# Stage 1 of an eight-core layer pair: six buffers for the weight maxima, and merged products moved from tile 0 into the turn to tile 1

### What does this kernel compute?

```
# x: 2048 x 1024 on each core
x = x + LN(minGRU(LN(x) @ Wz, LN(x) @ Wh)) * gamma + beta + LN(x)
                                   # k = LN(x) @ Wz, h = scan over positions
x = x + qat_lora(gelu(qat_lora(LN(x), W_fc)), W_proj)
                                   # W_fc, W_proj: scale = max|w| / 127, rounded; plus a rank 16 term
x = x + RWKV(LN(x), Wk, Wv, Wr, Wo)
x = x + tanh(LN(x) @ W @ aux1 @ aux2 + bias)
```

### What does the change do?

- The maxima chunks get six buffers for chunks 0 to 23 (two more in the second half of tile 2's X) and four from then on. Six chunks are loaded ahead of tile 1's X, where four were loaded behind it.
- The loads of the merged products' operands are issued at step 5 of tile 0, where they were at step 2; the second half of W1 goes with them, into the first half of tile 2's X, and no longer waits for merged product 15.
- The merged products run four a step, from step 10 of tile 0 to step 3 of tile 1; they ran two or three a step from step 7 of tile 0 to step 6 of tile 1.
- Tile 2's X is loaded at step 4 of tile 1, behind chunk 23's reduction and the last merged product; it was at step 12 of tile 0.
- The statistics of tile 1's norm move two steps later; rounding starts at step 6 of tile 1 where it was step 8, 12 quarters fall into tile 1 where it was 8, and the FFN groups allowed in tile 1 begin earlier. GpSimd rounds ahead of the normalization in a step, and its first casts (the gate weights) wait for half of tile 0's X, not for all of it. Two more of the last products of the first FFN tile lie ahead of the tail.

```diff
 HALF = (slice(0, 4), slice(4, 8))
-LN1_AT = {0: {1: range(0, 4), 2: range(4, 8)}, 1: {3: range(0, 4), 4: range(4, 8)}, 2: {5: range(0, 4), 6: range(4, 8)}}
-ROW1_AT = {0: 3, 1: 5, 2: 7}
-NORM1_AT = {0: {4: (0,), 5: (1,), 6: (2,), 7: (3,)}, 1: {6: (0,), 7: (1,), 8: (2,), 9: (3,)}, 2: {8: (0, 1), 9: (2,), 10: (3,)}}
+LN1_AT = {0: {3: range(0, 4), 4: range(4, 8)}, 1: {5: range(0, 4), 6: range(4, 8)}, 2: {5: range(0, 4), 6: range(4, 8)}}
+ROW1_AT = {0: 5, 1: 7, 2: 7}
+NORM1_AT = {0: {6: (0,), 7: (1,), 8: (2,), 9: (3,)}, 1: {7: (0,), 8: (1,), 9: (2,), 10: (3,)},
+            2: {7: (0,), 8: (1,), 9: (2,), 10: (3,)}}
 HS_LATE = {6: range(0, 4), 7: range(4, 7)}
 HS_SOON = {3: range(0, 2), 4: range(2, 4), 5: range(4, 5), 6: range(5, 6), 7: range(6, 7)}
-HS_AT = {0: HS_SOON, 1: HS_LATE, 2: {7: range(0, 7)}, 3: HS_SOON}
-COMP = {0: (0, 0, 0, 0, 0, 0, 0, 2, 3, 3, 3, 3, 2, 2), 1: (2, 2, 2, 2, 2, 2, 2, 0, 0, 0, 0, 0, 0, 0)}
-FILL = {0: (0, 1, 1, 2, 2, 2, 2, 2, 3, 2, 2, 2, 2, 1), 1: (3, 3, 3, 2, 2, 2, 3, 2, 3, 2, 2, 3, 2, 2),
+HS_AT = {0: HS_LATE, 1: {7: range(0, 7)}, 2: {7: range(0, 7)}, 3: HS_SOON}
+COMP = {0: (0, 0, 0, 0, 0, 0, 0, 0, 0, 0, 4, 4, 4, 4), 1: (4, 4, 4, 4, 0, 0, 0, 0, 0, 0, 0, 0, 0, 0)}
+FILL = {0: (1, 2, 2, 2, 2, 2, 2, 2, 2, 2, 2, 2, 2, 2), 1: (3, 3, 3, 3, 2, 2, 2, 2, 2, 2, 2, 2, 2, 1),
         2: (2, 2, 2, 0, 0, 0, 0, 0, 0, 0, 0, 0, 0, 0)}
-QUANT = {1: (0, 0, 0, 0, 0, 0, 0, 0, 1, 1, 1, 1, 2, 2), 2: (1, 1, 1, 2, 2, 2, 2, 2, 2, 2, 2, 2, 2, 2),
-         3: (2, 2, 2, 2, 2, 2, 2, 2, 3, 2, 3, 2, 3, 2)}
-FFCAP = {1: (0,) * 12 + (2, 2), 2: (1,) * 8 + (3,) * 6, 3: (1, 2) * 4 + (3,) * 6}
+QUANT = {1: (0, 0, 0, 0, 0, 0, 1, 1, 1, 1, 2, 2, 2, 2), 2: (1, 1, 1, 1, 0, 2, 2, 2, 2, 2, 2, 2, 2, 2),
+         3: (2, 2, 2, 2, 2, 2, 2, 2, 2, 2, 2, 2, 2, 2)}
+FFCAP = {1: (0,) * 9 + (1, 1, 1, 2, 2), 2: (1, 1, 1, 1, 1, 1, 1, 1, 2, 2, 2, 3, 3, 3), 3: (1, 2) * 4 + (3,) * 6}
 POST_Q, POST_F = 2, 3
...
     return (r // 16) * 8 + 4 * w + (r % 16) // 4, r % 4
+MAX_SIX = 24
+def max_buf(c):
+    return c % 6 if c < MAX_SIX else (c - MAX_SIX) % 4
 def quant_buf(n):
...
     X = [at("X%d" % t, t * 16 * KB, [P, KT, N], F32) for t in range(NT)]
-    MB = [at("MB%d" % i, (48 + 4 * i) * KB, [P, D], F32) for i in range(4)]
+    MB = [at("MB%d" % i, (48 + 4 * i if i < 4 else 24 + 4 * i) * KB, [P, D], F32) for i in range(6)]
     WZb = at("WZB", oW, [P, 2, KT, N], BF16)
     A1b = at("A1B", oQS, [P, KT, D], BF16)
-    W1b = [at("W1B%d" % i, o, [P, KT, N], BF16) for i, o in enumerate((oLO, oFP))]
+    W1b = [at("W1B%d" % i, o, [P, KT, N], BF16) for i, o in enumerate((oLO, 32 * KB))]
     A2b = at("A2B", oFP + 8 * KB, [P, KT, D], BF16)
...
     L1S = [ev("l1_w_out%d" % i, 16) for i in range(10)]
-    MBD = [ev("max_in%d" % i, 16) for i in range(4)]
+    MBD = [ev("max_in%d" % i, 16) for i in range(6)]
     QBD = [ev("quant_in%d" % i, 16) for i in range(4)]
...
                 lora(n)
-                if n > 57:
+                if n > 59:
                     pr(0, 1, n - 58)
...
         def reduce(c):
-            vw.wait_ge(*MBD[c % 4].at(c))
+            vw.wait_ge(*MBD[max_buf(c)].at(c))
             vw.wait_ge(*CONST.at())
                 vw.wait_ge(*MXALL.at("fc"))
-            ve.tensor_reduce(MX[:, col:col + 1], MB[c % 4][:], AX.X, OP.max, apply_absolute_value=True).then_inc(RED.mark(c), 1)
+            ve.tensor_reduce(MX[:, col:col + 1], MB[max_buf(c)][:], AX.X, OP.max, apply_absolute_value=True).then_inc(RED.mark(c), 1)
             if col == 31:
...
                         late.append((hf, num))
+        pr_add(0, 1, 0)
+        pr_add(0, 1, 1)
         quant(56)
         quant(59)
-        pr_add(0, 1, 0)
         x1_scale(NT - 1)
-        for m in range(1, 5):
-            quant(59 + m)
+        for m in range(2, 6):
+            quant(58 + m)
             pr_add(0, 1, m)
-        for m in range(5, KT):
+        for m in range(6, KT):
             pr_add(0, 1, m)
...
             ge.tensor_scalar(QB[b][:], QB[b][:], QS[:, o + 1:o + 2], MAGIC, OP.mult, OP.add).then_inc(QR.mark(n), 1)
-        gw.wait_ge(*XIN[0, 1].at())
+        gw.wait_ge(*XIN[0, 0].at())
         for h in range(2):
...
             for s in range(STEPS):
-                if (t, s) == (0, 2):
+                if (t, s) == (0, 5):
                     gw.wait_ge(*RED.at(nfill - 1))
                     cast(W1D[0], W1b[0][:], W1T[0])
+                    cast(W1D[1], W1b[1][:], W1T[1])
                 for _ in range(COMP.get(t, NO)[s]):
                     ncomp += 1
-                    if ncomp == 16:
-                        gw.wait_ge(*PC.at(15))
-                        cast(W1D[1], W1b[1][:], W1T[1])
                     if ncomp == 24:
...
                         max_one("fc" if nfill == 32 else "pr")
+                for n in quant_at[t, s]:
+                    quant_round(n)
                 for j in NORM1_AT.get(t, {}).get(s, ()):
                     norm1(t + 1, j)
-                for n in quant_at[t, s]:
-                    quant_round(n)
         for s in range(post):
...
             j, u = max_of(c)
-            if c >= 4:
-                yw.wait_ge(*RED.at(c - 4))
-            sy.dma_start(out=MB[c % 4][:], in_=WQ[j, :, u * D:(u + 1) * D]).then_inc(MBD[c % 4].mark(c), 16)
+            b = max_buf(c)
+            before = [p for p in range(c) if max_buf(p) == b]
+            if before:
+                yw.wait_ge(*RED.at(before[-1]))
+            sy.dma_start(out=MB[b][:], in_=WQ[j, :, u * D:(u + 1) * D]).then_inc(MBD[b].mark(c), 16)
         def quant_load(n):
...
         yw.wait_ge(*WHD[0].at())
+        for c in range(6):
+            max_load(c)
         x_half(1, 0)
         x_half(1, 1)
-        for c in range(4):
-            max_load(c)
-        nload, ncomp, nquant = 4, 0, 0
+        nload, nfill, nquant = 6, 0, 0
         for t in range(NT + 1):
             for s in range(STEPS if t < NT else post):
-                for _ in range(FILL.get(t, NO)[s] if t < NT else 0):
-                    if nload < 64:
-                        max_load(nload)
-                        nload += 1
-                if (t, s) == (0, 12):
+                nfill += FILL.get(t, NO)[s] if t < NT else 0
+                ahead = 6 if nfill < MAX_SIX - 6 else 4
+                while nload < min(64, nfill + ahead):
+                    max_load(nload)
+                    nload += 1
+                if (t, s) == (1, 4):
+                    yw.wait_ge(*RED.at(MAX_SIX - 1))
+                    yw.wait_ge(*PC.at(31))
                     x_half(2, 0)
                     x_half(2, 1)
-                for _ in range(COMP.get(t, NO)[s] if t < NT else 0):
-                    ncomp += 1
-                    if ncomp == 32:
-                        yw.wait_ge(*CE.at(31))
-                        for h in range(2):
-                            sy.dma_start(out=WCD[h], in_=WCe[:, :, h * N:(h + 1) * N]).then_inc(WCO.mark(h), 16)
+                if (t, s) == (1, 5):
+                    yw.wait_ge(*CE.at(31))
+                    for h in range(2):
+                        sy.dma_start(out=WCD[h], in_=WCe[:, :, h * N:(h + 1) * N]).then_inc(WCO.mark(h), 16)
                 if 0 < t < NT - 1 and s == 12:
...
                         nquant += 1
-                if (t, s) == (1, 5):
+                if (t, s) == (1, 2):
                     quant_load(0)
```

### Where does the old version spend its time?

One profiled execution on the slowest core, in us unless ns is written; L12 is line 12 of the kernel. 1 busy time (PEld: TensorE's weight loads), 2 busy tenths in 40 slices (PEclk: granted clock), 3 DMA queues, 4 the chain that ended last, 5 costly groups with the idle time before them and its releaser, 6 DMA issues.

```text
span 1287.2 us, 15246 instructions; the slowest of 8 cores (1270.1 to 1287.2 us)
## 1 busy us (share of the span) xinstructions
PE 1072.7 (83%) x4592; PEld 443.3 (34%) x4592; DVE 874.5 (68%) x1256; ACT 591.3 (46%) x890; POOL 178.5 (14%) x133
## 2 busy tenths in 40 slices
PE   3756997267877898899999999999999989968875
PEld 0212332012323333344434444444444434423322
DVE  5587758686738777839785429796339792398974
ACT  3533646265774275445345433346433345233442
POOL 0090004512274332210000000000000000000000
PEclk8877998578978898899999999999999999988998
DMA  8996695677724765886897544451554443014411
GB/s 149 236 206 175 170 229 179 177 240 235 245 82 158 243 199 170 274 185 213 203 222 228 197 173 189 142 183 68 194 201 168 154 166 129 35 58 142 161 66 65
DMA packets 45711, 222.30 MB, mean 173 GB/s; under 512 B 4544, under 2 KB 6720, under 8 KB 32576
## 3 DMA queue, kind: packets, MB, share of 16 engines
q1 hardware_dynamic: 38800, 193.02, 45.2%
q0 software_dynamic: 6832, 28.31, 11.9%
HBM read 202.44 MB, written 38.80 MB: 187 GB/s over the span
## 4 chain that ended last, share of the span: by engine, by line
PE 51%; DVE 17%; DMA 14%; issue 10%; ACT 5%; POOL 2%; DVEq 0%; SPq 0%; ACTq 0%; POOLq 0%
PE PS L479 14%; PE PS L495 13%; PE PS L578 4%; DMA MB<-WQ 4%; PE PS L406 3%; PE PS L430 3%; DMA QB<-WQ 3%; PE PS L411 3%; PE PS L523 3%; PE PS L551 3%; DVE ALF L954 2%; DMA LW<-KVR 2%; DMA X<-XT 2%; PE PS L392 2%; ACT SQQ L1175 2%
## 5 line engine op out<-in xcount | busy, mean ns | idle before, releaser
L479 PE MATMUL PS<-XF,FP 128*128 128x512 bf16 x1024 | 236.6, 389 | 13.7 <-DVE X L881 6.1
L495 PE MATMUL PS<-HM,FP 128*128 128x512 bf16 x1024 | 232.7, 384 | 0.6 <-DVE X L881 0.5
L479 PEld LDWEIGHTS PS<-XF,FP 128*128 128x128 bf16 x1024 | 100.0, 100 | 144.3 <-issue 34.8
L495 PEld LDWEIGHTS PS<-HM,FP 128*128 128x128 bf16 x1024 | 100.5, 99 | 125.5 <-issue 9.9
L865 DVE SCALAR_TENSOR_TENSOR FP<-QB,PS 128x512 bf16<-128x512 f32 x128 | 81.5, 681 | 74.9 <-POOL QB L1452 36.2
L1257 ACT ACTIVATE HM<-PS,SM,QS 128x512 bf16<-128x512 f32 x128 | 96.0, 776 | 71.3 <-PE PS L479 70.9
L388 PE MATMUL PS<-SQC,ONES 128*128 128x512 bf16 x120 | 53.3, 444 | 73.6 <-ACT SQQ L1175 63.1
L881 DVE SCALAR_TENSOR_TENSOR X<-PS,QS,X 128x512 f32<-128x512 f32 x64 | 47.4, 746 | 92.2 <-PE PS L495 92.2
L833 DVE TENSOR_REDUCE MX<-MB 128x1 f32<-128x1024 f32 x64 | 75.1, 1208 | 48.9 <-DMA MB<-WQ 48.8
L1452 POOL TENSOR_SCALAR QB<-QB,QS 128x1024 f32<-128x1024 f32 x64 | 73.8, 1155 | 191.4 <-DMA QB<-WQ 190.6
L1156 ACT ACT_TABLE_LOAD x70 | 89.8, 1283 | 4.3 <-DMA SM<-SMI 3.1
(11 more groups left out here) (130 smaller groups left out, 1596.4 us busy)
## 6 DMA issues: line engine op xcount, KB each, us to landing
FP<-QD SPq DMA_DIRECT2D x48, 1024.0 KB, 5.9
MB<-WQ SPq DMA_DIRECT2D x64, 512.0 KB, 7.8
QB<-WQ SPq DMA_DIRECT2D x64, 512.0 KB, 6.2
LW<-KVRD SPq DMA_DIRECT2D x24, 768.0 KB, 4.7
QD<-FP SPq DMA_DIRECT2D x16, 1024.0 KB, 6.4
X<-XT SPq DMA_DIRECT2D x8, 1024.0 KB, 11.0
LW<-WCD SPq DMA_DIRECT2D x8, 1024.0 KB, 4.8
YT<-X POOLq DMA_DIRECT2D x8, 1024.0 KB, 4.1
```

The source lines that it names most:

```text
L479: ins = te.matmul(b, w[:, kk, fs], XF[:, kk, :], start=(kk == 0), stop=(kk == KT - 1))
L495: ins = te.matmul(b, w[:, kk, os_], HM[:, kk, :], start=(kk == 0), stop=(kk == 15))
```

### What were the times without the change?

| what | value |
|---|---|
| median of 3 runs | 1290.4 us |
| the profiled execution's own time | 1288.24 us |
| its span, on its slowest core | 1287.2 us (the cores: 1270.1 to 1287.2) |
| TensorE matmul busy | 1072.7 us, 83% |
| VectorE busy | 874.5 us, 68% |
| ScalarE busy | 591.3 us, 46% |
| GpSimd busy | 178.5 us, 14% |
| DMA | 222.30 MB, mean 173 GB/s |
| granted TensorE clock, mean of the core | 0.919 |
| load of a maxima chunk, issue to landing | 7.8 us median |

### Faster or slower?

New time over old: 1.008, so slower.

The changed kernel takes 1301.44 us (median of 4 runs, 1299.74 to 1305.04); the kernel before took 1290.76 us beside it. The ratio is 1.008 with a 95% interval of 1.0041 to 1.0118: slower by 10.7 us, where 10 us faster was forecast. The profiled execution of the changed kernel took 1305.04 us; its span on its slowest core is 1304.0 us.

A forecast was written before the change was run, and what follows sets the result against it. The prediction held no engine full in stage 1, paced by a loop in which VectorE waits for chunks, with later work only shifted. Its terms, -11 + 8 - 7 = -10 us, gave 1280 us, range 1264 to 1296 us.

The forecast's parts named there:

- Tile 0, forecast -11 us: Stage 1, tile 0: earlier chunks and later casts save about half of VectorE's 22.8 us of waits for maxima chunks, -11 us.
- Tile 1's gates, forecast +8 us: Tile 1's gate steps: four merged products make each step 10.4 us over four steps, against 8.4 us before, +8 us.
- Steps 8 to 13 of tile 1 and the tail, forecast -7 us: Later tile 1 and stage 1's tail: shorter chunk wait, work moved into idle TensorE time, two fewer tail products, -7 us.
- Stage 2 was taken as only shifted: Behind stage 1: work unchanged and only shifted, so no term in the sum.
- The slower side: Waits for the second operand at step 10 and tile 2's X at step 5 cancel tile 0's gain: about 1299 us, chance 0.20.

### Why was the prediction wrong?

The prediction summed three terms, -11 us in tile 0, +8 us in tile 1's gate steps and -7 us in tile 1's later steps and the tail, to 1280 us. The kernel took 1301.44 us against 1290.76 us, ratio 1.008. The step that failed is one that the sum does not have: tiles 2 and 3 stand in it at nothing, without a reason, though the diff changes tile 2's table of FFN groups.

- **The main cause was not in the sum at all.** The new table of FFN groups begins the second-FFN products of tile 2 at step 9, where they began at step 10, and sets two of them at step 13, ahead of tile 3's second gate product, where they stood between tile 3's gates. From tile 2's last scan to tile 3's first, the mean of the eight cores grew from 83.4 to 96.0 us. With these groups alone back on their old steps, and all the rest of the change kept, the kernel took 1285.53 us, 0.9992 of the kernel before (0.9963 to 1.0021), and the stretch 84.9 us. In the kernel before, the early start alone made it 0.62% slower (1294.79 against 1286.64 us).
- **How it costs.** A product's PSUM bank is emptied by VectorE one step later. Behind step 9 comes VectorE's eight-part addition of step 10, so TensorE stood 16.77 us for a bank on the slowest core, and a product that used to run beside the addition ran behind it, ahead of the statistics of its result: from the addition's end to the first of these statistics it is 10.7 us in the mean of the cores, 5.1 us before. The length of the wait is not the loss: with the groups back TensorE still waits beside the addition (9.0 us on one core), and nothing is lost. At step 13 two products take 8.75 us on the way to the next gate, and TensorE then waits 4.73 us for their banks (a core of the kernel with the early start alone put back); from tile 3's first gate product to its second it is 32.6 us, 20.4 us before. In the mean span of the eight cores the changed kernel took 1291.0 us and the one with the groups back 1277.9 us; with the early start alone it is 4.6 us more than that, with the two late products alone 7.6 us more. On the slowest core each half alone kept most of the loss, 0.69% and 0.76%. TensorE is idle in the later steps of a tile on average, and for tile 1 the prediction took room for more work from that; at each point it waits for VectorE, and work put ahead of the next link of that chain lengthens it.
- **Tile 0, forecast -11 us: right in the number.** Tile 1's first scan comes 12.0 us earlier (151.1 to 139.1 us). The forecast took about half of VectorE's 22.8 us of waits for chunks. On the slowest core, from 36 to 155 us, they fell to 16.1 us, and TensorE's wait for the second merged operand, 9.0 us, which was not priced, went whole. With six chunks ahead but the casts and products back at their old steps, the scan came at 155.5 us and the chunk waits took 29.9 us. Without the later casts and products there is no gain; whether they need the buffers was not tried.
- **Tile 1's gates, forecast +8 us: the rhythm right, its place in the loss wrong.** The rhythm of 10.4 us is exactly there (10.36 us from gate to gate), but of the 12.9 us that the stretch grew, 10.8 lie between the first scan and the second (8.4 to 19.2 us). The next three scans, in that rhythm, took 31.6 us, and 29.9 us before. The forecast left out the products of steps 12 and 13 of tile 0 that still run when the first scan is done: TensorE works at them until 156.4 us, and VectorE waits 13.56 us for the second gate.
- **Steps 8 to 13 of tile 1 and the tail, forecast -7 us: right as a sum.** The tail gave 8.0 us, about the 7 us at which its two products were priced. The steps gave nothing (+1.0 us): VectorE's waits for chunks there, 12.4 us on the slowest core, went as forecast, and the stretch grew no shorter.
- **Stage 2 was taken as only shifted and lost 4.4 us** (697.9 to 702.3 us). On the slowest core TensorE waits 9.5 us for loads of the RWKV weights there, against 7.1 us before. With the FFN groups back the stage takes 699.6 us. Why the rest is lost was not tried.
- **The slower side was named with about the right time and the wrong place.** It put 1299 us on a wait for the merged operands at step 10 and on tile 2's late X at step 5. On no core does a wait of TensorE for a merged operand show; the second operand had landed 43 us after its issue. For tile 2's X ScalarE waits 1.4 to 2.8 us on four cores and not at all on the slowest.
- **GpSimd was a plausible rival and is not the cause.** More of its normalization now overlaps the addition of step 10 and stretches it to 14.95 us on the slowest core, from 7.78 us. With its old order back alone the kernel stayed at 1.0091 of the one before: in the mean of the cores the addition took 10.1 us instead of 12.6 but began 3.7 us later, and TensorE still waited 10.4 to 12.5 us for the bank. With its new order kept and the FFN groups back the loss was gone. The contention is not free, though: in that kernel the cores whose addition took 10.6 to 11.0 us came to tile 3's first scan 80.8 to 81.1 us after tile 2's last, and those where it took 15.4 us or more after 86.6 to 86.8 us.

In sum, the change without its FFN table in tile 2 is worth nothing measurable, since tile 1 takes back what tile 0 gives; with it, it costs 0.8%.

### What carries over to other kernels?

When a table moves work into idle slots of one engine, look for what frees that work's buffer, and in which step of the freeing engine's order that stands: a slot before a long in-order block of that engine is not free. Read the chain across each tile and not only in the tiles named by the change, as a table that steers four tiles changes all four. Undo such a table tile by tile, and then half by half, and compare the mean of the cores beside the slowest core: here the slowest core kept most of the loss with either half, while the mean gave each half its share, 4.6 and 7.6 us of about 12.

### What did the runs show of the hardware?

- The addition of step 10, whose two tensor inputs both lie in SBUF, took 14.95 us for eight instructions beside GpSimd's normalization, and 5.38 us in tile 3 without it; single ones went from 0.74 to 2.82 us, about the length of one GpSimd instruction (2.76 us). VectorE's scaling just ahead of it, which reads one tensor from PSUM, took its usual 5.36 us though GpSimd's normalization ran beside its second half. The Trainium skill, SBUF — State Buffer, "Who interferes with whom", says that a VectorE instruction with two SBUF inputs contends with a GpSimd instruction that reads SBUF, and calls the port pair that they share an exclusive lock. The trace agrees. These are VectorE and GpSimd of the changed kernel's slowest core:

```profile
383.06 5.36 DVE L810 SCALAR_TENSOR_TENSOR H<-H,SM,PS 128x512 f32<-128x512 f32 x8 [0.18 <-DVE H L803]
...
391.13 14.95 DVE L816 SCALAR_TENSOR_TENSOR X<-H,SM,X 128x512 f32<-128x512 f32 x8
```

```profile
386.13 2.36 POOL L1441 TENSOR_TENSOR TMP<-X,MU 128x1024 f32<-128x1024 f32 x1
388.63 2.34 POOL L1451 TENSOR_TENSOR XB<-TMP,RS 128x1024 bf16<-128x1024 f32 x1
391.12 2.12 POOL L1453 TENSOR_TENSOR X<-X,XB 128x1024 f32<-128x1024 f32 x1
...
397.51 2.76 POOL L1441 TENSOR_TENSOR TMP<-X,MU 128x1024 f32<-128x1024 f32 x1
```

- A wait of TensorE can cost twice. Behind the sparse work and waits of step 13 the next eight matmuls took 3.57 us (440.56 above) at a granted clock of 0.50 (440.5 to 444.1 us), the lower of its two clock levels, 1.2 GHz, where eight take 1.73 us at 2.4 GHz. Behind the 16.77 us wait the granted clock was 0.50, too (406.9 to 411.0 us). That of the whole stretch was 0.80 against 0.84 before the change.
